# First attention: the normalisation of x moves from VectorE to ScalarE

## The edit

ScalarE normalises x as `rstd * x + centre`, with `centre = -mean * rstd` computed once for all 16 batches by VectorE before the loop. It does so right after the keys' eviction of the same batch, in the same turn. VectorE's `norm` stays for the first two batches, ahead of the loop, alone.

```diff
+        centre = t.sb('centre', [128, B])
+        centre_ready = t.sem('centre_ready')
...
+            def norm(i, par, ahead):
+                b, q = batch(i, par, ahead)
+                act.wait_ge(xnT_made, b - 1)
+                at = slice(b, b + 1) if isinstance(b, int) else bass.ds(b, 1)
+                nc.scalar.activation(xn[q][:, :], k.x[:, b, :], ACT.Identity, bias=centre[:, at], scale=k.rstd[:, at]).then_inc(xn_ready, 1)
...
                         if g == 0 and (not is_last):
                             take_k(i, par, 2)
+                            norm(i, par, 2)
...
             for g in range(U):
                 exponentials(0, 0, 0, g)
+            act.wait_ge(centre_ready, 1)
             pair(0, True, False)
...
-                        if g == 0 and (not is_last):
-                            norm(i, par, 2)
...
             dve.wait_ge(rstd_ready, GROUPS)
+            nc.vector.scalar_tensor_tensor(out=centre[:, :], in0=k.mean[:, :], scalar=-1.0, in1=k.rstd[:, :], op0=ALU.mult, op1=ALU.mult).then_inc(centre_ready, 1)
             pair(0, True, False)
```

## What the kernel has to compute

```python
def _layernorm(x, axis=-1, eps=1e-05):
    m = jnp.mean(x, axis=axis, keepdims=True)
    v = jnp.var(x, axis=axis, keepdims=True)
    return (x - m) / jnp.sqrt(v + eps)
...
        Q = (query @ Wq.T + bq).reshape(B, S, H, dk).transpose(0, 2, 1, 3)
        K = (key @ Wk.T + bk).reshape(B, S, H, dk).transpose(0, 2, 1, 3)
        V = (value @ Wv.T + bv).reshape(B, S, H, dk).transpose(0, 2, 1, 3)
        scores = jnp.einsum('bhqd,bhkd->bhqk', Q, K) / jnp.sqrt(jnp.float32(dk))
        attn = jax.nn.softmax(scores, axis=-1)
        out = jnp.einsum('bhqk,bhkd->bhqd', attn, V)
...
    x = x + jnp.tanh(g_xattn[0]) * _L0_xattn_ref(_layernorm(x, axis=-1), ctx_1024, ctx_1024, L0_xattn_Wq, L0_xattn_bq, L0_xattn_Wk, L0_xattn_bk, L0_xattn_Wv, L0_xattn_bv, L0_xattn_Wo, L0_xattn_bo)
```

## Where the time went without the edit

| | before |
|---|---|
| median of 3 runs | 630.71 us (629.5 to 631.31) |
| the profiled execution | 630.23 us, span 628.4 us |
| TensorE busy | 538.3 us (86%) |
| VectorE busy | 363.6 us (58%) |
| ScalarE busy | 364.6 us (58%) |
| GpSimd busy | 357.9 us (57%) |

### One profiled run, no edit

How to read it: one execution, slowest core, us unless ns; L and a number is a source line. 1 busy time by engine, 2 the same in 40 slices (tenths; PEclk the granted TensorE clock), 3 DMA queues, 4 the chain that set the end, 5 groups by cost and what they waited for, 6 DMA issues and landing times. The chain is left out here.

```text
span 628.4 us, 14610 instructions
## 1 busy us (share of the span) xinstructions
PE 538.3 (86%) x4514; PEld 434.8 (69%) x4515; DVE 363.6 (58%) x957; ACT 364.6 (58%) x1138; POOL 357.9 (57%) x361
## 2 busy tenths in 40 slices
PE   5699999997999998999996798999999966007995
PEld 2365656655768768999964687888898856006995
DVE  5577778776383002344325799888988933701553
ACT  4789999993642664433345557676767641303663
POOL 4766666663237712445536788877878832360444
PEclk9899999999899999999998799999999995556999
DMA  3011111155401893222140054545334000022331
GB/s 105 6 55 60 59 59 59 59 194 168 174 17 57 325 336 129 75 69 71 52 145 2 8 201 147 183 171 194 109 136 161 2 2 9 34 101 67 95 91 42
DMA packets 34214, 63.30 MB, mean 101 GB/s; under 512 B 7280, under 2 KB 22640, under 8 KB 30800
## 3 DMA queue, kind: packets, MB, share of 16 engines
q1 hardware_dynamic: 27792, 41.51, 20.5%
q10 hardware_dynamic: 2592, 12.78, 5.2%
q0 software_dynamic: 3776, 8.31, 3.8%
HBM read 41.70 MB, written 26.50 MB: 109 GB/s over the span
## 5 line engine op out<-in xcount | busy, mean ns | idle before, releaser
L363 ACT ACTIVATE att_probs<-att_sc_ps,att_low 128x128 f32<-128x128 f32 x256 | 90.1, 380 | 2.3 <-DVE att_low L486 2.0
L435 POOL TENSOR_TENSOR att_probs<-att_probs,att_inv 128x512 f32<-128x512 f32 x64 | 66.5, 1041 | 43.6 <-DVE att_inv L506 43.6
L1411 POOL DMA_INDIRECT slots<-ffn_rowbuf,ffn_slot x48 | 48.8, 1016 | 53.8 <-ACT ffn_rowbuf L1341 21.3
L891 POOL TENSOR_TENSOR att_probs<-att_probs,att_low 128x512 f32<-128x512 f32 x64 | 66.7, 1042 | 17.0 <-DVE att_low L955 15.8
L896 POOL TENSOR_TENSOR att_probs<-att_probs,att_inv 128x512 f32<-128x512 f32 x64 | 67.6, 1056 | 15.3 <-DVE att_inv L962 15.2
L234 PE MATMUL att_sc_ps<-att_kT,att_qT 128*128 128x512 f32 x128 | 71.6, 648 | 2.0 <-issue 1.2
L1266 PE MATMUL ffn_bank<-ffn_xt,ffn_upw 128*128 128x128 f32 x496 | 69.8, 285 | 1.6 <-ACT ffn_xt L1358 1.5
L1419 POOL DMA_INDIRECT outs<-ffn_y,ffn_xin x39 | 37.8, 970 | 55.2 <-DVE ffn_y L1546 51.9
L1276 PE MATMUL ffn_bank<-kept_wdn,ffn_hT 128*128 x496 | 68.0, 281 | 0.6 <-issue 0.3
L1358 ACT ACTIVATE ffn_xt<-ffn_bank 128x128 f32<-128x128 f32 x62 | 17.2, 278 | 87.7 <-PE ffn_bank L1254 86.2
L1266 PEld LDWEIGHTS ffn_bank<-ffn_xt,ffn_upw 128*128 128x128 f32 x496 | 62.6, 198 | 4.1 <-ACT ffn_xt L1358 2.6
(11 more groups left out here) (198 smaller groups left out, 1154.6 us busy)
## 6 DMA issues: line engine op xcount, KB each, us to landing
kv<-kept_kv ACTq DMA_DIRECT2D x12, 1024.0 KB, 4.0
kept_kv<-kv SPq DMA_DIRECT2D x12, 1024.0 KB, 4.9
kept_wup<-in_up SPq DMA_DIRECT2D x16, 256.0 KB, 4.6
kept_wdn<-in_down SPq DMA_DIRECT2D x16, 256.0 KB, 5.3
ffn_xin<-slots SPq DMA_DIRECT2D x23, 128.5 KB, 2.2
ffn_xin<-slots SPq DMA_DIRECT2D x39, 65.0 KB, 1.8
slots<-in_padding SPq DMA_DIRECT2D x8, 260.0 KB, 3.7
slots<-in_padding SPq DMA_DIRECT2D x8, 257.0 KB, 5.8
```

Source lines behind the costliest of these rows:

```text
L363: last = nc.scalar.activation(p[:, hh, :], src[:, hh, :], ACT.Exp, bias=low[U * q + g][:, hh:hh + 1], scale=-1.0, accum_out=total[U * q + ...
L435: nc.gpsimd.tensor_tensor(p, p, wide(inv[U * q + g][:, :], S), ALU.mult).then_inc(probs_ready, 1)
L891: nc.gpsimd.tensor_tensor(p, p, wide(low[U * (b % 2) + g][:, :], S), ALU.subtract).then_inc(shifted, 1)
L1411: nc.gpsimd.indirect_dma_start(slots_dram.rearrange("t s c -> (t s) c"), bass.IndirectOffsetOnAxis(slot[p][:, b:b + 1], 0), rowbuf[p][:, b ...
```

## Expected

The prediction took ScalarE's work plus one round trip per batch (keys' eviction, transpose, copy) as the first attention loop's whole period. It added 14 x 0.32 = 4.5 us, forecasting 635.2 us, range 632.4 to 637.4 us.

## On the chip

Run time stayed within half a per cent, up by 0.42%.

| | before | after |
|---|---|---|
| median of 22 runs each | 630.25 us (625.81 to 633.24) | 632.75 us (628.86 to 635.03) |
| ratio to before | | 1.0042, 95% interval 1.0024 to 1.0061 |
| the profiled execution | 630.23 us, span 628.4 us | 631.58 us, span 629.7 us |
| ScalarE busy | 364.6 us | 369.6 us |
| VectorE busy | 363.6 us | 360.4 us |

What follows compares the result with a forecast made beforehand.

Steps and rivals of the forecast that it cites:

- 0.34 us per batch less on VectorE: First attention's loop: the work removed from VectorE, where nothing on the path waits for it, so no gain.
- 0.32 us a batch: First attention's loop: how much later ScalarE's new instruction ends than the keys' eviction; over 14 batches 4.5 us.
- upper bound: High cost per batch in the loop: 0.37 us, as four Identity activations with per-partition bias take without overlap; 5.2 us total.
- lower bound: Low cost per batch in the loop: 0.17 us, an activation following another before that has ended; 2.4 us total.
- extra multiply before the loop: Before the loop: multiply of 16 columns and ScalarE's wait for it, while ScalarE waits for keys anyway; should cost nothing.
- the later stages: After the first attention: they begin after it and shift with it, adding no term of their own.
- The bounds of the sum: Loop cost over 14 batches: 2.4 us at the low bound, 5.2 us at the high bound.
- the rival: Loop: activation hides behind the eviction, TensorE's queue comes forward, time stays 630.9 us; chance of within 0.3% 0.11.

Runs made afterwards that it cites:

- kernel before, second trace: The kernel before, unchanged, traced again; 629.11 us, 0.9991 of its own other runs (0.9975 to 1.0007).
- changed kernel, second trace: The changed kernel, unchanged, traced again; 634.42 us at a mean granted clock of 0.933.
- changed kernel, third trace: The changed kernel, unchanged, traced once more; 633.16 us at a mean granted clock of 0.939.

## Looking back

### Why the prediction was right in direction and mechanism, and high in size

**What bounds the loop.** The prediction took ScalarE's in-order work, with its wait of 0.48 us for TensorE's transpose, for the whole period of a batch. That was right. With the normalisation on ScalarE ahead of the exponentials, outside that wait, a turn took 8.62 us in place of 8.27, and the kernel 4.3 us more than before (1.0068, 1.0041 to 1.0094). And 0.34 us per batch less on VectorE brought nothing: with the same work moved to ScalarE but prepared one batch earlier the kernel was at 0.9992 of before, with an interval of 0.9976 to 1.0008.

**The main cause.** The slowdown from 630.25 to 632.75 us comes from the dependency that the change puts into ScalarE's round trip: keys' eviction, normalisation, TensorE's transpose, copy. From the start of the eviction to the start of the copy it took 1.23 us where it had been 0.92. With the same normalisation in the same place, but for the batch after, so that the transpose does not wait for it, that distance was 0.91 us, two turns took 16.53 us (before 16.54, changed kernel 17.07), and the kernel 629.27 us, as before (629.86 us beside it). ScalarE's added busy time fits into its own wait; being waited for is what costs.

**The size of a turn.** The prediction put the cost at 0.32 us a batch, 14 x 0.32 = 4.5 us. The round trip did grow by 0.31 us (1.23 - 0.92), but a turn only by 0.27 (17.07 - 16.54, halved), which makes 3.7 us in 14 turns. The prediction counted how much later the normalisation ends than the eviction. That was 0.37 us, its upper bound. Of these, 0.06 come off because the wait for the transpose is 0.42 us in place of 0.48, and about 0.06 more because the queries' eviction follows the copy by 1.64 us in place of 1.70; TensorE's product of the queries starts that much sooner behind the copy (1.22 us in place of 1.27). So the term was too small for what it stood for and still too large for the turn, from which the prediction took nothing off; sized right, it would have given 5.2 us and missed by more. The lower bound, 0.17 us, was misread: it is the distance between the starts of the copy and of the exponential, and by their ends the same rows give 0.25 us. The extra multiply before the loop cost nothing, as predicted: it took 0.17 us at 19.5 us, and ScalarE had exponentials until 21.9 us and then waited 2.56 us for the keys.

The Trainium skill, "ScalarE: Activation LUTs", section "What ACT_TABLE_LOAD costs", gives about 280 ns plus 0.833 ns per element for an activation with a bias pointer, some 93 ns for each further pointer, and an overlap of some 93 ns between neighbours; as an estimate from that page the normalisation would end 0.39 us after the eviction. The trace has 0.37 us, but from other parts: 0.56 us of length and 0.19 of overlap, where the page has 0.48 and 0.09; the measured ones decide.

**What follows the loop.** The prediction let the later stages begin after the attention and shift with it. That step failed, in the attention's drain (its last products) and at the start of the experts' stage, where TensorE's clock falls in some executions and not in others. VectorE's row statistics mark the end of each batch; the last two enclose the drain, and the router product belongs to the experts. Five traces, in us:

| | to the last but one row statistics | from there to the last | on to the first router product | rest of the span |
|---|---|---|---|---|
| kernel before, first trace | 150.5 | 4.05 | 10.1 | 463.8 |
| kernel before, second trace | 151.0 | 4.05 | 8.7 | 463.2 |
| changed kernel, first trace | 154.5 | 4.05 | 7.8 | 463.4 |
| changed kernel, second trace | 153.6 | 5.2 | 9.8 | 463.9 |
| changed kernel, third trace | 154.1 | 5.2 | 9.6 | 462.4 |

Up to the drain the changed kernel is behind by 2.6 to 4.0 us, around the 3.7 of the turns; its first turn alone varied between 9.2 and 10.7 us. Behind the router all five agree to 1.5 us. From the last but one row statistics to the router the kernel before took 14.1 and 12.8 us, and the changed kernel 11.9 us where the clock stayed at 1.00 but 15.0 and 14.8 us where it fell. So here the later stages did not simply shift: the changed kernel gained up to 2.2 us or lost up to 2.3.

So the loop's share of the slowdown is shown; that these gains lower the median to 2.6 us above before is likely, but not shown. 6 of its 22 executions had a mean granted clock of 0.944 or more, as the first trace had (median 630.4 us), and no execution of the kernel before for which a clock is on record (0.943 at the most). Over the 32 of those that were timed in two series, up to a mean clock of 0.936 the medians are 634.32 us (10 executions of the changed kernel) and 630.56 (14 of the kernel before), 3.8 us apart; from 0.937 to 0.941 they are 632.03 (6) and 628.97 (17), 3.1 us apart. But these executions of the two kernels were not timed side by side, and the 1.2 us that the low clock cost the changed kernel in the drain may be part of these differences. Whether the change makes executions with the higher clock more frequent, by the moment at which the attention ends, or whether this was chance, stays open: the executions of the kernel before that were timed beside the changed one have no recorded clock.

**The range.** The bounds of the sum, 2.4 and 5.2 us, give 633.1 to 635.9 us from the 630.71 us on which 635.2 rests. The range on record, 632.4 to 637.4 us, is wider on both sides without a reason given, and the measured 632.75 us lies in what was added below. Against the 630.25 us measured beside it the same bounds give 632.6 to 635.4 us, and the result lies at the lower end. The clock behind the loop was no term of the sum; that it did not carry the median out of the range is luck. The 630.9 us at which the rival lets the time stay are 0.2 us above that base, and nothing says why.

**The way that it could have ended not slower**, with the activation hidden behind the eviction and TensorE's queue brought forward by VectorE's earlier reciprocal, did not come about. The reciprocal did come earlier, 1.18 us ahead of the keys' eviction in place of 0.94, but TensorE's queue did not: its next product began 0.09 us after that eviction's start in place of 0.10, and then TensorE sat idle for 0.39 us waiting for the normalisation. The time of before came back only with the normalisation prepared a batch ahead.

### What to carry to other kernels

Before work is moved to the engine that sets the pace, look for the wait in that engine's own chain, and ask whether the moved instruction lies within what is waited for or beside it. The same activation cost 0.35 us a turn ahead of the exponentials, 0.27 in the round trip, and nothing in the shadow of a wait of 0.48 us, where its result was needed a turn later. And where a clock can fall at a stage's start, compare several traces of either kernel, stretch by stretch, before a difference of a few us is put down to the change.

### What the runs showed of the hardware

- How far one activation of ScalarE starts after another depends on the pair: the normalisation began 0.25 us after the eviction and overlapped it by 0.19; the exponential behind a normalisation came 0.39 us after that one's start; the four query evictions on 32 partitions followed each other at 0.37 us without overlap.
- On 128x128 operands the normalisation took 0.48 to 0.56 us on ScalarE, with two per-partition operands, where VectorE had needed 0.34.
- The same program, the changed kernel, met TensorE's clock at 1.00 in one execution and at 0.50 in two others (2.4 and 1.2 GHz) at the start of the experts' stage, behind the drain of the attention, in which TensorE was busy for about half of the time (2.12 us of 4 in the first): 7.8 us to the router at 1.00, 9.6 and 9.8 us at 0.50. The Trainium skill, "TensorE: Matmul & The Clock Gate", section "What's actually happening", says that activity releases the throttle on this clock, that idleness brings it back, and that one kernel starts with more or fewer slow matmuls from run to run. The traces agree that it varies from run to run; they show it in mid-kernel, where the clock did not fall every time after the same half-idle stretch.
